# Softmax denominators on all partitions: one product with a matrix of ones, and a wide reciprocal

**Profile.** How to read it: one execution, slowest core, us unless ns; L and a number is a source line. 1 busy time by engine, 2 the same in 40 slices (tenths; PEclk the granted TensorE clock), 3 DMA queues, 4 the chain that set the end, 5 groups by cost and what they waited for, 6 DMA issues and landing times. The chain is left out here.

```text
span 2265.3 us, 42128 instructions
## 1 busy us (share of the span) xinstructions
PE 1955.6 (86%) x15723; PEld 1379.9 (61%) x15723; DVE 1636.8 (72%) x3055; ACT 1242.1 (55%) x2103; POOL 969.3 (43%) x961
## 2 busy tenths in 40 slices
PE   3489999999999996699999999999999986957668
PEld 2346565565655664487777777777887863534446
DVE  3387787777787764588899999898888875533354
ACT  0256565565655652386676777676777752212222
POOL 0166656657566661285667776633333200000000
PEclk7699999999999997798899999899999987987879
DMA  1300000000000003744444444444544500015500
GB/s 49 78 27 14 14 14 27 13 15 14 14 27 1 1 1 101 81 122 107 118 116 109 111 109 100 94 111 106 127 109 111 142 2 1 0 48 129 133 0 7
DMA packets 83075, 141.66 MB, mean 63 GB/s; under 512 B 25680, under 2 KB 63656, under 8 KB 78156
## 3 DMA queue, kind: packets, MB, share of 16 engines
q1 hardware_dynamic: 78566, 120.18, 22.2%
q10 hardware_dynamic: 4326, 19.02, 3.0%
HBM read 111.43 MB, written 27.75 MB: 61 GB/s over the span
## 5 line engine op out<-in xcount | busy, mean ns | idle before, releaser
L1048 DVE CUSTOM_DVE_ANT_0 attn_prob<-attn_score,heads_bias 100x1444 f32<-100x1444 f32 x256 | 424.2, 1657 | 104.3 <-PE attn_score L843 102.1
L971 ACT ACTIVATE attn_prob<-attn_prob,attn_nmax 100x1444 f32<-100x1444 f32 x256 | 383.8, 1499 | 146.7 <-DVE attn_nmax L1048 139.7
L1363 POOL TENSOR_TENSOR attn_acc<-attn_acc,attn_z 121x400 f32<-121x400 f32 (+2 forms) x352 | 366.1, 1040 | 71.2 <-ACT attn_z L1526 24.0
L853 PEld LDWEIGHTS attn_ring<-k_ident,attn_prob 100*121 100x121 f32 (+1 forms) x3072 | 377.5, 192 | 27.4 <-issue 6.5
L1519 ACT ACTIVATE attn_z<-attn_score,attn_bias 121x400 f32<-121x400 f32 (+2 forms) x416 | 246.2, 592 | 255.8 <-PE attn_score L1400 252.8
L853 PE MATMUL attn_ring<-k_ident,attn_prob 100*121 100x100 f32 (+1 forms) x3072 | 376.3, 274 | 0.1
L1400 PE MATMUL attn_score<-attn_Q,attn_kT 128*121 128x400 f32 (+2 forms) x832 | 355.0, 510 | 19.4 <-DVE attn_rm L1584 16.1
L1411 PE MATMUL attn_av<-attn_z,attn_V 121*128 121x400 f32 (+2 forms) x832 | 357.9, 515 | 0.0
L1588 DVE SCALAR_TENSOR_TENSOR attn_rm<-attn_score,attn_bias,attn_rm 121x400 f32<-121x400 f32 (+2 forms) x384 | 242.6, 632 | 149.3 <-ACT attn_z L1519 145.0
L784 POOL TENSOR_TENSOR attn_pT<-attn_pT,heads_GT 121x400 f32<-121x400 f32 x216 | 221.1, 1040 | 149.0 <-ACT attn_pT L964 148.7
L964 ACT COPY attn_pT<-attn_ring 121x400 f32<-121x400 f32 x408 | 198.1, 489 | 99.6 <-PE attn_ring L853 91.7
(11 more groups left out here) (422 smaller groups left out, 2790.9 us busy)
## 6 DMA issues: line engine op xcount, KB each, us to landing
heads_stack<-keyparts SPq DMA_DIRECT2D x192, 270.8 KB
keyparts<-heads_kparts SPq DMA_DIRECT2D x16, 1083.0 KB, 5.4
heads_keys<-ctxT ACTq DMA_DIRECT2D x14, 722.0 KB, 6.3
attn_kT<-ctxT SPq DMA_DIRECT2D x10, 722.0 KB, 9.5
attn_V<-in_ctx SPq DMA_DIRECT2D x10, 665.5 KB
ctxT<-attn_ctxT SPq DMA_DIRECT2D x8, 722.0 KB, 3.3
attn_ctx<-in_ctx SPq DMA_DIRECT2D x8, 665.5 KB
heads_Q<-queries SPq DMA_DIRECT2D x16, 225.0 KB
```

The source lines that it names most:

```text
L853: i_ = nc.tensor.transpose(ps[0:kc, x * T:(x + 1) * T], prob[:, s % NP, c0:c0 + kc], ident[0:T, 0:T])
L971: nc.scalar.activation(p, p, ACT.Exp, bias=nmax[:, n % 2, h_:h_ + 1], scale=-1.0, accum_out=den[:, n % 2, h_:h_ + 1]).then_inc(prob_ready, 1)
L1048: v.tensor_tensor_reduce(prob[:, s % NP, :], s_ps[0:T, 0:S2], bias[n % 2][:], 1.0, FLT_MAX, ALU.add, ALU.min, nmax[:, n % 2, h_:h_ + 1]).t ...
L1363: nc.gpsimd.tensor_tensor(a[0:kc, :], a[0:kc, :], zz[0:kc, c, :], ALU.add).then_inc(summed, 1)
```

**Starting point.**

- median of 3 runs: 2261.88 us (2258.64 to 2268.04)
- profiled execution: 2267.29 us, its span 2265.3 us
- busy over the span: PE, DVE, ACT, POOL: 1955.6, 1636.8, 1242.1, 969.3 us
- busy in 150 to 860 us: PE, DVE, ACT, POOL: 677.78, 543.09, 414.71, 451.88 us
- granted TensorE clock in 150 to 860 us: 0.97
- reciprocals of the denominators (L1612): 32, 5.5 us in all, from 147.9 to 853.4 us
- copies of the spread reciprocals (L1532): 32, median 482 ns, from 152.4 to 857.6 us

**Reference program.**

```python
xn = layer_norm(x, g1, b1)                  # the context, 1444 rows
ln_lat = layer_norm(latents, g2, b2)        # the 100 tokens
q = ln_lat @ Wq
kv = jnp.concatenate([xn, ln_lat], axis=1) @ Wkv
k, v = jnp.split(kv, 2, axis=-1)
...
weight = jnp.einsum('bhld,bhnd->bhln', q * scale, k * scale)
weight = jnp.where(full_mask[:, None, None, :], weight, neg)
weight = jax.nn.softmax(weight.astype(jnp.float32), axis=-1)
out = jnp.einsum('bhln,bhnd->bhld', weight, v)
return out.transpose(0, 2, 1, 3).reshape(b, l, heads * dim_head) @ Wout
```

**Change tried.** The ones become a matrix of 128 columns, so that one product of ones with acc gives the denominator of each of the 400 columns on all 128 partitions. VectorE takes the reciprocal of 128 x 400 from the bank into R. Job R, its four transposes, ScalarE's copy and the small tile rd go.

```diff
--- before.py
+++ after.py
@@ -1239,7 +1239,6 @@
             at(k, 4, f"out{k - 3}")
         if 0 <= k - 2 < NG:
             at(k, 8, f"den{k - 2}")
-            at(k, 11, f"R{k - 2}")
         n, j = divmod(k, G0)
         if n < B - 1:
             if j == 0:
@@ -1253,7 +1252,7 @@
                     at(k, c, f"X{x}.{n + 1}")
         if k in (18, 22, 26, 30):
             at(k, 6, {18: "W", 22: "D0", 26: "D1", 30: "D2"}[k])
-    OF = {"mT": "v", "den": "v", "out": "v", "R": "a", "C": "a", "Q": "a", "X": "a", "W": "a", "D": "a", "B": "v"}
+    OF = {"mT": "v", "den": "v", "out": "v", "C": "a", "Q": "a", "X": "a", "W": "a", "D": "a", "B": "v"}
 
     first = ["B0"] + [f"{x}.0" for x in ("C0", "C1", "C2", "Q0", "Q1", "Q2", "Q3", "X0", "X1", "X2")]
     jobs = first + [x for k in range(NG + 3) for c in range(NCH0) for x in extras.get((k, c), [])]
@@ -1274,13 +1273,13 @@
         z = [sb(f"z{i}", [KC, NCH0, GT4]) for i in range(3)]
         rm = [sb(f"rm{i}", [KC, GT4]) for i in range(2)]
         acc = [sb(f"acc{i}", [KC, GT4]) for i in range(2)]
-        nm, rd = sb("nmax", [T, 2, 4]), sb("rden", [T, 2, 4])
+        nm = sb("nmax", [T, 2, 4])
         R = [sb(f"R{i}", [P, GT4]) for i in range(2)]
         Y = [sb(f"Y{i}", [P, GT4]) for i in range(2)]
         cn, stage = sb("ctx", [KC, NC_CTX, D]), sb("ctxT", [P, S2])
         st, mv, rs = sb("st", [KC, NC_CTX, 6]), sb("mv", [KC, NC_CTX, 2]), sb("rs", [KC, NC_CTX])
         keep, keepf = sb("keep", [B, S2], U8), sb("keepf", [B, S2])
-        MB, ones, marks = sb("bias", [KC, NCH0, B]), sb("ones", [KC, 2]), sb("marks", [1, 2])
+        MB, ones, marks = sb("bias", [KC, NCH0, B]), sb("ones", [KC, P]), sb("marks", [1, 2])
         s_ps, r_ps = s_.banks("score", R0), s_.banks("ring", 2)
         m_ps, av_ps = s_.banks("max", 1)[0], s_.banks("av", 2)
 
@@ -1433,18 +1432,8 @@
                 def denominators(k):
                     ps = take(f"den{k}")
                     pe.wait_ge(summed, (k + 1) * (NCH0 - 1))
-                    for x in range(4):
-                        i_ = nc.tensor.matmul(ps[0:T, 2 * x:2 * x + 2], acc[k % 2][:, x * T:(x + 1) * T], ones[:],
-                                              start=True, stop=True)
-                    i_.then_inc(ring_full, 1)
-
-                def spread(k):
-                    ps = take(f"R{k}")
-                    pe.wait_ge(dve_out, ring.emptied(0, f"den{k}", "v"))
-                    for x in range(4):
-                        i_ = nc.tensor.transpose(ps[:, x * T:(x + 1) * T], rd[:, k % 2, x:x + 1].broadcast_to([T, P]),
-                                                 ident[0:T, 0:T])
-                    i_.then_inc(ring_full, 1)
+
+                    nc.tensor.matmul(ps[:, 0:GT4], ones[:], acc[k % 2][:], start=True, stop=True).then_inc(ring_full, 1)
 
                 def output(k):
                     j = k % G0
@@ -1496,8 +1485,6 @@
                                 output(k - 3)
                             elif what == "den":
                                 denominators(k - 2)
-                            elif what == "R":
-                                spread(k - 2)
                             elif what == "W":
                                 W2.turn(pe, take(name)).then_inc(ring_full, 1)
                             elif what == "D":
@@ -1524,12 +1511,6 @@
                     act.wait_ge(shifted, part(k, p) + 1)
                     zz = z[k % 3][:, lo:hi, :]
                     nc.scalar.activation(zz, zz, ACT.Exp).then_inc(p_ready, 1)
-
-                def spread(k):
-                    act.wait_ge(ring_full, ring.full(0, f"R{k}"))
-                    if k >= 2:
-                        act.wait_ge(y_ready, k - 1)
-                    nc.scalar.copy(R[k % 2][:], bank(f"R{k}")[:, 0:GT4]).then_inc(act_out, 1)
 
                 def prepared(name):
                     what, x, n = name[0], int(name[1]), int(name[3:])
@@ -1559,9 +1540,7 @@
                             expo(k - 1, c - 5)
                         for name in extras.get((k, c), []):
                             what = job_kind(name)
-                            if what == "R":
-                                spread(k - 2)
-                            elif what == "W":
+                            if what == "W":
                                 act.wait_ge(ring_full, ring.full(0, name))
                                 nc.scalar.copy(W2.w[:], bank(name)[:].rearrange("p (m d) -> p m d", d=D)).then_inc(act_out, 1)
                             elif what == "D":
@@ -1608,12 +1587,11 @@
                     name = f"den{k}"
                     dve.wait_ge(ring_full, ring.full(0, name))
                     if k >= 2:
-                        dve.wait_ge(ring_full, ring.full(0, f"R{k - 2}"))
-                    v.reciprocal(rd[:, k % 2, :], bank(name)[0:T, 0:8].rearrange("t (g a) -> t g a", a=2)[:, :, 0]
-                                 ).then_inc(dve_out, 1)
+                        dve.wait_ge(y_ready, k - 1)
+                    v.reciprocal(R[k % 2][:], bank(name)[:, 0:GT4]).then_inc(dve_out, 1)
 
                 def divide(k):
-                    dve.wait_ge(act_out, ring.emptied(0, f"R{k}", "a"))
+                    dve.wait_ge(dve_out, ring.emptied(0, f"den{k}", "v"))
                     dve.wait_ge(av_full, k + 1)
                     if k >= 2:
                         dve.wait_ge(ring_full, ring.full(0, f"out{k - 2}"))
```

**Predicted.** TensorE was taken to set the pace in the first layer's attention, busy 678 of 710 us. Seven layernorm groups (17 us) plus 25 others (15 us) minus TensorE's saving (8.5 us) gave about +23 us: 2285 us, range 2264 to 2308.

**Outcome.** Run time went up by 1.7%.

| | before | after |
|---|---|---|
| median | 2262.14 us (4 runs, 2258.64 to 2268.04) | 2299.09 us (4 runs, 2298.07 to 2304.67) |
| ratio | | 1.0172 (95%: 1.0147 to 1.0198) |
| profiled execution, its span | 2267.29, 2265.3 us | 2298.74, 2296.9 us |
| up to the first group's first maximum (VectorE) | 104.4 us | 106.7 us |
| first to last group's first maximum (VectorE), called the stage | 104.37 to 812.33, 707.96 us | 106.67 to 846.35, 739.68 us |

The kernel is slower by 37 us in the medians. The profiled execution before took 5 us more than its median, so the two spans differ by only 31.6 us. The attention of the first layer is 35.5 us longer: 31.7 us in the stage and 3.8 us in the drain, where the last groups are finished without new scores. Up to the first maximum there are 2.3 us more, and the later layers, whose code is the same, took 6.2 us less.

A forecast was written before the change was run, and what follows sets the result against it.

The forecast's parts named there:

- The size of the reciprocal: On VectorE, the reciprocal growing from 4 to 400 columns: estimated 2.6 us, 2.4 us more per group, 78 us over the stage.
- The product of ones: On TensorE, one product of 400 columns (0.68 us) replacing four narrow ones (0.65 us): no gain.
- The seven layernorm steps: Groups where VectorE also applies the next image's layernorm and is the limit: all the added time lands, 7 x 2.4 = 17 us.
- The other 25 groups: Attention groups without layernorm application: banks and VectorE's later gaps absorb most; 0.6 us a group allowed, 15 us.
- the seven waits: TensorE's few real waits in the first layer's attention, all on VectorE, one per layernorm group: 16.1 us in seven places.
- TensorE's saving: The spreading on TensorE goes, 0.34 us a group, 11 us over 32 groups; counted in 25 groups, 8.5 us off.

**Why the prediction was right in direction and range, and 14 us short in its likeliest value.**

The forecast was slower by 23 us, 2285 us (2264 to 2308); measured were 37 us and 2299.09 us, ratio 1.0172 (1.0147 to 1.0198). A step below is the time from one group's first running maximum to the next one's, 31 of them from the first group to the last, which together are called the stage. A step has 13 chunks, and the wide reciprocal stands at chunk 8. The drain is what follows up to TensorE's first product behind the attention.

**The main cause.** The reciprocal of 128 x 400 values holds VectorE for 2.65 us in each of 32 groups, in place of 0.17 us, and delays the running maxima for which TensorE waits. With a multiplication of the same shape in its place (0.56 us; the heads' outputs stay undivided) and everything else kept, the kernel took 2254.24 us, 45 us less than with the reciprocal. The kernel before with such a reciprocal added, which reads no PSUM bank and whose result is unused, took 2293.03 us against 2263.84 us. The cost was there in both directions, with the wide product and without it.

**The size of the reciprocal: right.** It was extended from 4 and 48 columns (173 and 442 ns, 6.1 ns a column) to 400: 2.6 us; measured 2.65. The Trainium skill, "VectorE: DVE Perf Modes", section "First, the fixed hardware budget", says that the reciprocal runs as an iterated divide with a repeat count of 8. The trace agrees in kind: 2649 ns against 564 ns for a multiplication from the same bank, 4.7 times as long.

**The product of ones: right.** It was put at no gain: 0.67 us now, 0.65 us for the four narrow ones.

**The seven layernorm steps: right on the whole, the sum in part by luck.** In the seven steps in which VectorE also applies the next image's layernorm, all of the added 2.4 us was to land, 17 us. They grew by 19.5 us, and the seven steps behind them got 2.5 us shorter, which was not foreseen; both together grew by 16.9 us. A part of the giving back is, by the rows, the clock: in the kernel before, TensorE waits 2.5 us and then has a granted clock of 0.56 (near its level of 1.2 GHz, where 1.00 is 2.4) for the first 5.3 us of the next step; after, the slow stretch starts 3.4 us before the layernorm step ends. In the fourth image the mean granted clock of the two steps goes from 1.00 and 0.85 to 0.93 and 0.94.

**The other 25 groups: the step that failed.** I allowed 0.6 us of stall each, "the banks and VectorE's later gaps should take up most of it". In the 15 steps that are neither a layernorm's application, nor behind one, nor the first two, the stage grew by 15.1 us, where the allowance less the saving makes 15 x (0.6 - 0.34) = 3.9 us; these 11 us are most of the 14. As TensorE had 0.34 us less to do in each, the stalls were (15.1 + 15 x 0.34) / 15 = 1.35 us a step, over twice the allowance; against the kernel with the multiplication the same 15 steps are longer by 21.1 us, 1.41 each. Two things were overlooked. Around the reciprocal and the shift behind it 3.95 us pass between two maxima, about what TensorE needs to fill the three score banks (3 x 1.35 us), and the copy and the maximum of the first bank come on top: waits for a bank rose from 7 to 43. And the backlog has a date: the transposed maxima at chunk 1 of the next step need the group's last maximum. TensorE waited for it in the kernel before already, 8 times and 10.6 us in all, beside the seven waits that the prediction took for the only real ones; after, it is 14 times and 32.7 us. VectorE's gaps lie mostly behind that date, 0.43 to 0.79 us each at chunks 2 to 5. With the reciprocal put at chunk 11, nearer to it, the kernel took 2303.25 us and TensorE's waits for that maximum grew from 32.7 to 68.3 us. With product and reciprocal at chunk 3, where those gaps are and the whole step lies ahead, it took 2271.65 us. In two halves at chunks 8 and 10 it took 2288.03 us.

**The drain: put at nothing.** It was 3.8 us longer after (56.4 to 60.1 us). It matters more for the early place: with product and reciprocal at chunk 3 the stage is 2.2 us shorter than in the kernel before, and the 8.4 us by which the medians still differ stand in the drain, 9.7 us longer, where TensorE waits up to 9.22 us for GpSimd's sums.

**TensorE's saving: right in size, wrong as a credit.** I took off 25 x 0.34 = 8.5 us. Without the reciprocal the saving is there in sum: the stage with the multiplication is 11.4 us shorter than before, near 32 x 0.34. It isn't spread as assumed: 6.0 us fall in the 15 steps, 5.0 in the seven behind a layernorm step, and the layernorm steps have none. Beside the reciprocal it is worth 0.9 us: the stage lasts 740.5 us with the old spreading and an added reciprocal, and 739.7 us without the spreading. In the whole time it doesn't show either, 2293.03 against 2299.09 us. Once TensorE waits for VectorE in every step, its 11 us less count for next to nothing. The claim that the saving counts in the 25 groups and the claim that they stall could not both stand.

**What stays open.** Of the 37 us in the medians, 35.5 stand in the stage and the drain of the two profiled executions. Which of the drain's waits makes its 3.8 us was not followed up. How much of the rest is the clock and how much the bank alone was not tried separately, nor was a fourth score bank, nor a later place for the transposed maxima, nor the early place for all groups but the last ones. Why the 0.34 us spread so unevenly over the steps is not known.

**What to carry to other kernels.**

Replacing a narrow operation plus spreading by one wide operation moves work between engines; cost it by the form it takes, since VectorE's reciprocal of 128 x 400 takes 4.7 times as long as a multiplication of it, and 0.17 us for 100 x 4 says nothing of 128 x 400. When an engine off the limit gets a longer block, don't weigh its idle time over the whole step: count the idle time between the block and the next thing that the limiting engine needs from it, and don't credit savings on the limiting engine in steps where it then waits. The place of such a block can be worth more than its length: with the same 2.65 us the kernel took 27 us less at chunk 3 than at chunk 8. Look at the last rounds by themselves: what the next step's work hides in the middle of a loop stands bare at its end.

**What the runs showed of the hardware.**

The reciprocal costs nearly the same from SBUF as from a PSUM bank (2621 and 2649 ns for 400 columns), and two halves of 200 columns cost 2 x 1.40 us against one of 2.65.

The clock of TensorE after a wait. Stretches of the kernel after: 454.42 to 459.27 us, with TensorE idle for 3.9 us, then the next 6 us, then the 5.7 us behind (columns as above, with the granted clock third from the end):

```profile
454.42:459.27 4.85, 0.94 (x3) 0.32 (x3) 4.85 (x6) 0.59 (x1) 4.47 (x5) 0.91 0.00 0
459.27:465.34 6.07, 6.07 (x12) 3.47 (x13) 5.76 (x9) 0.59 (x1) 4.84 (x4) 0.51 0.19 50
465.34:471.00 5.66, 5.66 (x28) 3.79 (x27) 3.50 (x7) 2.65 (x5) 0.03 (x1) 1.00 0.40 77
```

The wait of 3.9 us, with one of 1.5 us shortly ahead of it, is followed by 6 us at half the clock, 1.2 GHz; a pair of 400-column products that otherwise takes 0.67 us takes 1.33 there. In the kernel before, behind a wait of 2.53 us that ends at 446.69 us:

```profile
446.69:452.00 5.31, 5.14 (x12) 2.90 (x13) 2.67 (x5) 0.71 (x2) 3.81 (x4) 0.56 0.59 128
```

The Trainium skill, "TensorE: Matmul & The Clock Gate", Part 1, says that the throttled clock is the default and that activity releases it; the rows agree, with 0.51 behind the wait and 1.00 behind 6 us of products.
